# A transformer layer on eight cores: the output bias added by the matrix engine, the last pair's values made in reverse, and two more key groups ahead

## The chip, the cores and the metric

The kernel runs on the eight cores of one Trainium2 chip. Time is device time in microseconds of the slowest core. The cores don't exchange data: each has one quarter (1024) of the tokens of one of two sequences as its own, and makes keys and values of all 4096 tokens of its sequence itself.

## What is computed

The reference, cut to what matters here:

```python
x = x + attn(layernorm(x))      # x: (2, 4096, 2048)
x = x + ffn(layernorm(x))
# attn: q, k, v = h @ Wq + bq, h @ Wk + bk, h @ Wv + bv   (64-wide heads, 32 of them)
#       softmax(q k^T / sqrt(32)) v, heads joined, @ Wo + bo
# ffn:  silu(h @ Wg^T) * (h @ Wu^T), @ Wd^T; weights are integers less 128, times a scale per row
```

## The kernel before

All stages run in one program. `S` and `L` are offsets of the on-chip memory, and many tiles share bytes with tiles of other stages.

**Start (33 steps).** A block of 128 tokens of x (1 MiB) is loaded by SyncE (SP) into one of four buffers `xst`, once GpSimd has finished with the buffer's last block. VectorE takes the statistics (L977 to L981), ScalarE makes the scale and shift (L791 to L797), GpSimd writes the normalized block `xn` (L327), TensorE (PE) turns it (L570) and ScalarE copies it to `lnxT` (L804). The five small parameter loads (L431 to L435) stand ahead of x in SP's queue, and GpSimd's four weight loads (`wkb`, `wvb`, `wqb`, `wk1`, 1 MiB each, cast to bf16) are issued at once (L307 to L310). After each four blocks PE makes a group: 16 matmuls that give keys, values or queries of 512 tokens for one pair of heads. `STAGE_A` lists which group (kind, pair, tile) or norm item ("n") follows which step. The items after step 32 are k7, v7 of pair 0, k3 of pair 1, the norm item n1, then k4 and k5 of pair 1. The largest norms of keys and queries bound the scores: VectorE's maximum goes through memory (`normD`, `nbc`: SP's `bound`, L449), and ScalarE and VectorE make `biasP`, without which no exponential starts.

**Attention (384 visits).** 16 pairs of heads, two halves of 512 own tokens each, 12 visits j = 0 to 11 a half: visit V is (p, h, j) with V = 24p + 12h + j. `NB` gives 3 or 2 blocks of 128 keys a visit (2 at j = 2, 3, 7, 8), `B0` the first block: 0, 3, 6, 8, 10, 13, 16, 19, 21, 23, 26, 29. In a visit PE makes the scores (L646, L648; once ScalarE is through with the last visit's), ScalarE the exponentials `ptA`, `ptB` (L871), VectorE sums them in `acc` (L1103), and PE multiplies the last visit's with the values (L601, L603). Behind it PE works on a piece of a group for a later pair: `PIECE` gives 16 matmuls or 8 a visit, `RING` the order of the groups (k 0 to 7, q 0 and 1, v 0 to 7 of pair 1, then of pair 2, ...). 24 visits carry 18 groups, exactly one pair. `AHEAD` is how many key groups of pair 1 are made in the start already: 6. All groups use one PSUM bank, 7: the first matmul of a group waits until ScalarE has copied the last one out (L832), which it does at the start of the visit behind the one that ended it. That copy first waits, for keys of pair p >= 2, until pair p - 2 has scored the blocks that it overwrites (`scored`, L819 to L823), since the keys have two buffers, and for values until `vt`, one of three, has been transposed into `vc` by SP (L446). Own groups end at visit 351 here.

**Output projection.** 16 output parts of 15 matmuls each (pairs 0 to 14, one tile of 128 tokens by 512 columns, `out_part`, L614) are laid on the visits 360 to 380, in bank 7 again. VectorE adds each to the residual tile `res` (L1073) once GpSimd has added the output bias `bob` to that tile (L377). The output weights are cast to bf16 in memory (`woD`, one load a pair, L369). SP loads them (4 MiB, L486) and the features (L490, L497, L502, 128 KiB each) once all groups are done, as their tiles lie on `lnxT`, and the residual tiles (L492, L504). A tail without visits adds pair 15 to the first 1024 columns (`last_pair`, L685) and makes the second 1024 columns (`second_half`, L695, 32 matmuls a tile of 128 tokens), with the second normalization, `turn` and the residual's store beside it. The feed-forward part that follows (L721 on) isn't touched by the change.

## Time and profile before

| | us |
|---|---|
| median of the runs | 2840.42 (2840.08 to 2840.76) |
| the profiled execution | 2839.5 |
| its span, slowest core | 2837.9 |
| spans of the eight cores | 2832.4 to 2837.9 |
| start, up to the first exponential | 0 to 183.4 |
| visits | 183.4 to 1894.2 |
| tail of the output projection | 1894 to about 1987 |
| PE busy over the span | 2639.7 (93%) |
| VectorE, ScalarE, GpSimd busy | 1955.9, 1788.9, 456.4 |

Engines are named PE (TensorE), PEld (its weight loads), DVE (VectorE), ACT (ScalarE), POOL (GpSimd) and SP (SyncE). Busy time is summed over instructions; a matmul is pipelined, so its own time is longer than its distance to the next. PEclk is the granted TensorE clock as a share of full speed. The span runs from the first to the last instruction.

### The profile page before, as it was taken

What the parts mean: (1) busy time and instruction counts of PE and PEld (TensorE: products, weight loads), DVE (VectorE), ACT (ScalarE), POOL (GpSimd) and SP (SyncE); (2) the same over time, 40 slices, a digit from 0 to 9 for tenths busy, and PEclk for the clock granted to TensorE, in tenths of its full rate; (3) what the DMA queues carried; (4) which work ended last, traced back from release to release, by engine and by line L of the source; (5) the groups of instructions that cost most, each with busy time, mean ns of one, the idle gap of its engine ahead of it and who ended that gap; (6) DMA issues with size and microseconds to landing.
All of it is one profiled execution on the core that took longest, in us unless ns stands there. A gap on an engine that the chain in (4) does not pass through costs nothing.

```text
span 2837.9 us, 41661 instructions; the slowest of 8 cores (2832.4 to 2837.9 us)
## 1 busy us (share of the span) xinstructions
PE 2639.7 (93%) x14016; PEld 1067.7 (38%) x14016; DVE 1955.9 (69%) x1935; ACT 1788.9 (63%) x1810; POOL 456.4 (16%) x421
## 2 busy tenths in 40 slices
PE   4889999999999999999999995677999999999998
PEld 3433333333333333333333331224444444444443
...
DMA packets 128863, 210.15 MB, mean 74 GB/s; under 512 B 78480, under 2 KB 88208, under 8 KB 121616
## 3 DMA queue, kind: packets, MB, share of 16 engines
...
## 4 chain that ended last, share of the span: by engine, by line
PE 79%; issue 5%; ACT 5%; DVE 5%; DMA 4%; POOL 1%; SPq 0%; DVEq 0%; ACTq 0%; POOLq 0%
PE PSA L546 29%; PE PSA L723 18%; PE PSA L778 10%; PE PSA L646 9%; PE PSA L601 7%; ACT ptB L871 3%; DVE acc L1103 2%; DMA xst<-xb 2%; PE PSA L698 2%; PE PSA L628 1%; PE PSA L611 1%; ACT ptA L871 1%; DVE stat L977 1%; DMA normD<-nmax 1%; DMA featsD<-ft 1%
## 5 line engine op out<-in xcount | busy, mean ns | idle before, releaser
L1103 DVE TENSOR_TENSOR acc<-acc,ptA 128x1536 f32<-128x1536 f32 (+1 forms) x352 | 586.9, 1667 | 291.4 <-ACT ptA L871 289.0
L871 ACT ACTIVATE ptA<-PSA,biasP 128x1536 bf16<-128x1536 f32 (+1 forms) x384 | 536.8, 1398 | 204.3 <-PE PSA L646 194.6
L1103 DVE TENSOR_TENSOR acc<-acc,ptB 128x1536 f32<-128x1536 f32 (+1 forms) x352 | 598.6, 1701 | 0.1
L871 ACT ACTIVATE ptB<-PSA,biasP 128x1536 bf16<-128x1536 f32 (+1 forms) x384 | 534.8, 1393 | 0.0
L546 PE MATMUL PSA<-lnxT,wvb 128*128 128x512 bf16 x2048 | 472.0, 380 | 0.0
L546 PE MATMUL PSA<-lnxT,wkb 128*128 128x512 bf16 x1920 | 447.0, 384 | 2.3 <-ACT lnxT L804 2.2
L646 PE MATMUL PSA<-qc,kc 64*128 64x512 bf16 x1024 | 288.7, 382 | 84.1 <-ACT ptB L871 71.7
L778 PE MATMUL PSA<-wdb,gu 128*128 128x512 bf16 x1408 | 304.7, 379 | 2.1 <-DVE gu L1148 1.6
L601 PE MATMUL PSA<-ptA,vc 128*64 128x512 bf16 x1024 | 297.0, 392 | 2.4 <-ACT ptB L871 2.4
L603 PE MATMUL PSA<-ptB,vc 128*64 128x512 bf16 x1024 | 297.1, 393 | 0.0
L648 PE MATMUL PSA<-qc,kc 64*128 64x512 bf16 x1024 | 290.6, 384 | 0.0
L546 PEld LDWEIGHTS PSA<-lnxT,wvb 128*128 128x128 bf16 x2048 | 186.5, 98 | 263.6 <-issue 62.4
L546 PEld LDWEIGHTS PSA<-lnxT,wkb 128*128 128x128 bf16 x1920 | 177.8, 99 | 257.6 <-issue 69.7
L723 PE MATMUL PSA<-xS,wS 128*128 128x512 bf16 x1056 | 242.3, 379 | 0.0
L320 POOL TENSOR_TENSOR sq<-kc 128x512 bf16<-128x512 bf16 x128 | 170.3, 1345 | 308.0 <-ACT kc L832 253.9
L885 ACT ACTIVATE wr<-wr,n 128x1024 bf16<-128x1024 bf16 x176 | 199.1, 1145 | 12.6 <-DMA wr<-wu 12.6
L1218 DVE TENSOR_TENSOR tmp<-PSA,sdb 128x512 f32<-128x512 f32 x32 | 22.1, 692 | 262.2 <-PE PSA L778 259.3
L778 PEld LDWEIGHTS PSA<-wdb,gu 128*128 128x128 bf16 x1408 | 137.5, 98 | 169.1 <-issue 3.9
L1138 DVE TENSOR_TENSOR wS<-wr 128x1024 bf16<-128x1024 bf16 x220 | 136.1, 684 | 87.3 <-ACT wr L885 87.3
L646 PEld LDWEIGHTS PSA<-qc,kc 64*128 64x128 bf16 x1024 | 69.1, 94 | 284.0 <-issue 256.1
L963 ACT ACTIVATE wdb<-wdb,n 128x2048 bf16<-128x2048 bf16 x44 | 88.0, 2002 | 130.7 <-DMA wdb<-wd 130.7
L723 PE MATMUL PSA<-xS,wr 128*128 128x512 bf16 x704 | 160.7, 381 | 8.3 <-DVE xS L1115 7.3
(110 smaller groups left out, 2682.6 us busy)
## 6 DMA issues: line engine op xcount, KB each, us to landing
...
```

The costliest lines, as they stand in the source:

```text
L320: g.tensor_tensor(out=sq[:, i * 512:(i + 1) * 512], in0=src[:, c0:c0 + 512], in1=src[:, c0:c0 + 512], op=ALU.mult).then_inc(g_sq, 1)
L546: i = t.matmul(bkf(bank), w[:, m * 128:(m + 1) * 128], lnx[:, 4 * tg:4 * tg + 4, m * 128:(m + 1) * 128], start=(m == 0), stop=(m == 15))
L601: t.matmul(PSA[0:64, 3072:3584], vc[p % 2][:, b * 128:b * 128 + 64], ptA[V % 2][:, s * 512:(s + 1) * 512], start=(b == 0), stop=(b == 31))
L603: k = t.matmul(PSA[64:128, 3072:3584], vc[p % 2][:, b * 128 + 64:(b + 1) * 128], ptB[V % 2][:, s * 512:(s + 1) * 512], start=(b == 0), sto ...
L646: ka = t.matmul(bkf(s), kc[p % 2][0:64, b * 128:(b + 1) * 128], qc[p % 2][0:64, h * 512:(h + 1) * 512], start=True, stop=True)
L648: kb = t.matmul(bkf(3 + s), kc[p % 2][64:128, b * 128:(b + 1) * 128], qc[p % 2][64:128, h * 512:(h + 1) * 512], start=True, stop=True)
L723: k = t.matmul(bkf(bank), w[:, f * 128:(f + 1) * 128], x[:, f * 512:(f + 1) * 512], start=(start and f == 0), stop=(stop and f == 7), skip ...
L778: k = t.matmul(bkf(tt), gu[:, hc * TO + tt * 128:hc * TO + (tt + 1) * 128], wdb[fb % 2][:, i * D + h * 512:i * D + (h + 1) * 512], start=( ...
L871: s.activation(out=pt[V % 2][:, 0:w], in_=PSA[:, bank * 512:bank * 512 + w], func=AF.Exp, bias=biasP[p % 2][:, half:half + 1], scale=1.0). ...
L885: s.activation(out=wr[q % 3][:, 1024 * i:1024 * (i + 1)], in_=wr[q % 3][:, 1024 * i:1024 * (i + 1)], func=AF.Identity, bias=n128[:, :], sc ...
L1103: v.tensor_tensor(out=dst, in0=dst, in1=src, op=ALU.add).then_inc(v_sm, 1)
L1138: v.tensor_tensor(out=ws[:, 1024 * i:1024 * (i + 1)], in0=w[:, x], in1=w[:, y], op=op).then_inc(v_ws, 1)
```

## The change

- The five small loads move behind x's fourth block; x's first block is loaded in four column quarters; GpSimd issues the weight loads behind its blocks 0, 1, 2 and 6; VectorE makes `bqs` at step 4.
- `AHEAD` is 8; the norm item goes ahead of k3, and k6, k7 of pair 1 are made in the start; VectorE's `product(0)` and `negative(0)` stand behind the copies of k5 and k6.
- The values of pair 15 are made from tile 7 down to 0. Groups end at visit 348.
- Output parts hold pairs 0 to 13 and the bias. They start at visit 349: eight parts at visits 349 to 359, the other eight at 364 to 379 in pieces of 8 and 7 matmuls. Token tiles come in the order 4 to 7, 0 to 3.
- The bias is split by GpSimd into three bf16 parts (`b_hi`, `b_mid`, `b_lo`, four rows each) that three small DMAs put in rows 0 to 11 of `b3`; `sel` picks the rows, and one matmul adds 512 columns of it (`bias`). GpSimd's eight additions to `res` are gone.
- SP loads the output weights behind the transposition of v6, the features of pairs 0 to 13 in one DMA behind v4, residual tile 4 behind v2, and the other seven tiles behind `bound(15)`.
- The output weights are cast two loads a pair in pairs 0 to 7.
- `last_pairs` adds pairs 14 and 15; that of tile 7 comes a tile earlier; the second half begins with its bias.

```diff
@@ -30,7 +30,14 @@
...
-AHEAD = 6
+AHEAD = 8
...
+def vorder(p):
+    return range(8) if p < NP - 1 else range(7, -1, -1)
@@ -44,11 +51,12 @@
...
-STAGE_A[32] = [("k", 0, 7), ("v", 0, 7), ("k", 1, 3), ("n", 0, 1), ("k", 1, 4), ("k", 1, 5)]
+STAGE_A[32] = [("k", 0, 7), ("v", 0, 7), ("n", 0, 1), ("k", 1, 3), ("k", 1, 4), ("k", 1, 5), ("k", 1, 6),
+               ("k", 1, 7)]
...
-         for it in [("k", p, g) for g in range(8)] + [("q", p, g) for g in range(2)] + [("v", p, g) for g in range(8)]
+         for it in [("k", p, g) for g in range(8)] + [("q", p, g) for g in range(2)] + [("v", p, g) for g in vorder(p)]
@@ -87,14 +95,23 @@
...
+NO = NP - 2
+LAST_GROUP = max(v for v in range(NVIS) if PIECES[v])
 OUTS = {}
 _o, _m = 0, 0
-for _v in range(NVIS - 24, NVIS):
-    if _o < 16:
-        _m1 = min(15, _m + PIECE[_v % 12])
+for _v in range(LAST_GROUP + 1, NVIS):
+    if _o < 16 and not NVIS - 24 <= _v < NVIS - 20:
+        _m1 = min(NO + 1, _m + (PIECE[_v % 12] if _v < NVIS - 24 else 8))
         OUTS[_v] = (_o, _m, _m1)
-        _o, _m = (_o + 1, 0) if _m1 == 15 else (_o, _m1)
+        _o, _m = (_o + 1, 0) if _m1 == NO + 1 else (_o, _m1)
 assert _o == 16
+def out_tile(o):
+    return (o // 2 + 4) % 8, o % 2
@@ -304,10 +326,11 @@
...
-        g.dma_start(out=wkb[:, :], in_=wk[0][:, :]).then_inc(d_wk, 16)
-        g.dma_start(out=wvb[:, :], in_=wv[0][:, :]).then_inc(d_wv, 16)
-        g.dma_start(out=wqb[:, :], in_=wq[0][:, :]).then_inc(d_wq, 16)
-        g.dma_start(out=wk1[:, :], in_=wk[1][:, :]).then_inc(d_wk1, 16)
+        g.wait_ge(g_set, 9)
+        g.tensor_tensor(out=sel[:, :], in0=identb[:, 0:4], in1=identb[:, 4:8], op=ALU.add).then_inc(g_set, 1)
+        g.wait_ge(g_set, 10)
+        g.tensor_tensor(out=sel[:, :], in0=sel[:, :], in1=identb[:, 8:12], op=ALU.add).then_inc(g_set, 1)
         def square(p, unit, i):
@@ -326,6 +349,15 @@
...
+            if n == 0:
+                g.dma_start(out=wkb[:, :], in_=wk[0][:, :]).then_inc(d_wk, 16)
+            elif n == 1:
+                g.dma_start(out=wvb[:, :], in_=wv[0][:, :]).then_inc(d_wv, 16)
+            elif n == 2:
+                g.dma_start(out=wqb[:, :], in_=wq[0][:, :]).then_inc(d_wq, 16)
+            elif n == 6:
+                g.dma_start(out=wk1[:, :], in_=wk[1][:, :]).then_inc(d_wk1, 16)
             if n == 15:
@@ -365,17 +397,32 @@
...
-            if h == 1 and j == 5:
-                g.dma_start(out=woD[p // 8][:, p % 8, :], in_=wo[p // 8][:, p % 8, :]).then_inc(d_wc, 16)
-            if p == NP - 2 and h == 1 and j == 5:
-                g.wait_ge(t_pr, MADE[-1])
-                g.dma_start(out=bob[:, :], in_=bo.ap().unsqueeze(0).partition_broadcast(128)).then_inc(d_bo, 16)
-        g.wait_ge(d_bo, 16)
-        for i in range(8):
-            g.wait_ge(d_res[i], 16)
-            g.tensor_tensor(out=res[:, i * D:(i + 1) * D], in0=res[:, i * D:(i + 1) * D], in1=bob[:, :],
-                            op=ALU.add).then_inc(g_bo, 1)
+            if j == 5 and p < 8:
+                i = 2 * p + h
+                g.dma_start(out=woD[i // 8][:, i % 8, :], in_=wo[i // 8][:, i % 8, :]).then_inc(d_wc[i // 8], 16)
+            if p == NP - 2 and h == 1 and j == 1:
+                g.wait_ge(t_pr, MADE[IDX[("q", NP - 1, 1)]])
+                g.dma_start(out=b4[:, :], in_=bo.ap().rearrange("(g c) -> g c", c=512)).then_inc(d_bo, 16)
+                g.wait_ge(d_bo, 16)
+                g.tensor_copy(out=b_hi[:, :], in_=b4[:, :]).then_inc(g_bo, 1)
+                g.wait_ge(g_bo, 1)
+                g.tensor_tensor(out=b4[:, :], in0=b4[:, :], in1=b_hi[:, :], op=ALU.subtract).then_inc(g_bo, 1)
+                g.wait_ge(g_bo, 2)
+                g.tensor_copy(out=b_mid[:, :], in_=b4[:, :]).then_inc(g_bo, 1)
+                g.wait_ge(g_bo, 3)
+                g.tensor_tensor(out=b_lo[:, :], in0=b4[:, :], in1=b_mid[:, :], op=ALU.subtract).then_inc(g_bo, 1)
+                g.wait_ge(t_n, 3 * NP - 1)
+                g.memset(b3[0][:, :], 0.0).then_inc(g_b3, 1)
+                g.wait_ge(g_b3, 1)
+                g.wait_ge(g_bo, 4)
+                for i, part in enumerate((b_hi, b_mid, b_lo)):
+                    g.dma_start(out=b3[0][4 * i:4 * i + 4, :], in_=part[:, :]).then_inc(d_b3, 16)
+                g.wait_ge(v_kq, 3 * NP)
+                g.wait_ge(d_b3, 48)
+                g.tensor_copy(out=b3[1][:, :], in_=b3[0][:, :]).then_inc(g_b3, 1)
         def gate_or_up(q):
@@ -456,12 +497,28 @@
...
+        def own(i):
+            e.dma_start(out=res[:, i * D:(i + 1) * D], in_=xb[i * 128:(i + 1) * 128, :]).then_inc(d_res[i], 16)
         for n in range(33):
             if n < 32:
                 if n >= 4:
                     e.wait_ge(g_nx, n - 3)
-                e.dma_start(out=xst[n % 4][:, :], in_=xb[n * 128:(n + 1) * 128, :]).then_inc(d_x[n % 4], 16)
+                if n == 0:
+                    for c in range(4):
+                        e.dma_start(out=xst[0][:, 512 * c:512 * (c + 1)],
+                                    in_=xb[0:128, 512 * c:512 * (c + 1)]).then_inc(d_x0, 16)
+                else:
+                    e.dma_start(out=xst[n % 4][:, :], in_=xb[n * 128:(n + 1) * 128, :]).then_inc(d_x[n % 4], 16)
+                if n == 3:
+                    e.dma_start(out=bqr[:, :], in_=bq[:, :]).then_inc(d_set, 16)
+                    e.dma_start(out=bks[:, :], in_=bk[:, :]).then_inc(d_set, 16)
+                    e.dma_start(out=bvs[:, :], in_=bv[:, :]).then_inc(d_set, 16)
+                    e.dma_start(out=sgc[:, :], in_=sg[:, :]).then_inc(d_set, 16)
+                    e.dma_start(out=suc[:, :], in_=su[:, :]).then_inc(d_set, 16)
@@ -470,8 +527,27 @@
             r = ends(V - 1)
             if r is not None and RING[r][0] == "v":
                 values(RING[r])
+                if RING[r] == ("v", NP - 1, 6):
+                    e.wait_ge(t_pr, MADE[r])
+                    e.wait_ge(d_wc[0], 16 * 8)
+                    e.dma_start(out=wob[0][:, :], in_=woD[0].rearrange("r c x -> r (c x)")).then_inc(d_wo[0], 16)
+                if RING[r] == ("v", NP - 1, 4):
+                    e.wait_ge(t_pr, MADE[r])
+                    e.wait_ge(d_ft[0], 16 * NO)
+                    e.wait_ge(d_ft[1], 16 * NO)
+                    e.dma_start(out=featsT[:, 0:NO * TO].rearrange("p (q t) -> p q t", t=TO),
+                                in_=featsD.ap()[0:NO].rearrange("q p t -> p q t")).then_inc(d_fl[0], 16)
+                if RING[r] == ("v", NP - 1, 2):
+                    e.wait_ge(t_pr, MADE[r])
+                    own(4)
             if h == 1 and j == 4 and p < NP - 1:
                 bound(p + 1)
+                if p == NP - 2:
+                    e.wait_ge(t_pr, MADE[-1])
+                    for i in (5, 6, 7, 0, 1, 2, 3):
+                        own(i)
             ps = V // 12
@@ -479,32 +555,14 @@
                 if q // 2 < NP - 1:
                     e.dma_start(out=featsD[q // 2][:, (q % 2) * 512:(q % 2 + 1) * 512],
                                 in_=ft[q % 2][:, :]).then_inc(d_ft[q % 2], 16)
-            if p == NP - 2 and h == 1 and j == 5:
-                e.wait_ge(t_pr, MADE[-1])
-                e.wait_ge(d_wc, 16 * 16)
-                e.dma_start(out=wob[0][:, :], in_=woD[0].rearrange("r c x -> r (c x)")).then_inc(d_wo[0], 16)
-            if p == NP - 2 and h == 1 and j == 7:
-                e.wait_ge(d_ft[0], 16 * 15)
-                for q in range(NP - 1):
-                    e.dma_start(out=featsT[:, q * TO:q * TO + 512], in_=featsD[q][:, 0:512]).then_inc(d_fl[0], 16)
-                for i in range(4):
-                    e.dma_start(out=res[:, i * D:(i + 1) * D], in_=xb[i * 128:(i + 1) * 128, :]).then_inc(d_res[i], 16)
             if p == NP - 1 and h == 0:
-                if j == 0:
-                    e.wait_ge(d_ft[1], 16 * 14)
-                    for q in range(NP - 2):
-                        e.dma_start(out=featsT[:, q * TO + 512:(q + 1) * TO],
-                                    in_=featsD[q][:, 512:1024]).then_inc(d_fl[1], 16)
                 if j == 7:
+                    e.wait_ge(d_ft[0], 16 * 15)
                     e.wait_ge(d_ft[1], 16 * 15)
                     q = NP - 2
-                    e.dma_start(out=featsT[:, q * TO + 512:(q + 1) * TO], in_=featsD[q][:, 512:1024]).then_inc(d_fl[2], 16)
-                    for i in range(4, 8):
-                        e.dma_start(out=res[:, i * D:(i + 1) * D], in_=xb[i * 128:(i + 1) * 128, :]).then_inc(d_res[i], 16)
-                    e.dma_start(out=wol[:, :], in_=woD[0][:, 7, 1024:2048]).then_inc(d_wo[1], 16)
+                    e.dma_start(out=featsT[:, q * TO:(q + 1) * TO], in_=featsD[q][:, :]).then_inc(d_fl[1], 16)
+                    e.wait_ge(d_wc[1], 16 * 8)
                     for c in (0, 8):
@@ -590,10 +648,11 @@
...
-            if h == 0:
+            if h == 0 and (p < NP - 1 or j == 0):
+                last = (B0[j] + NB[j] - 1) // 4 if p < NP - 1 else 0
                 for back in (2, 1, 0):
-                    n = V_NUM[("v", p, (B0[j] + NB[j] - 1) // 4)] - back
+                    n = V_NUM[("v", p, last)] - back
@@ -604,6 +663,10 @@
...
+        def bias(dst, g, start, stop):
+            return t.matmul(dst, sel[:, g:g + 1].broadcast_to([128, 128]), b3[g // 2][:, :], start=start, stop=stop)
         def denominators(ps):
             t.wait_ge(v_tot, 2 * ps + 2)
@@ -613,23 +676,21 @@
...
-            tt, cb = o // 2, o % 2
+            tt, cb = out_tile(o)
             if m0 == 0:
                 if o:
                     t.wait_ge(v_op, o)
                 else:
                     t.wait_ge(*copied(RING[-1]))
                     t.wait_ge(d_wo[0], 16)
-                    t.wait_ge(d_fl[0], 16 * 15)
-                if o == 8:
-                    t.wait_ge(d_fl[1], 16 * 14)
-                    t.wait_ge(d_fl[2], 16)
-            for fi in range(m0, m1):
-                k = t.matmul(bkf(7), featsT[:, fi * TO + tt * 128:fi * TO + (tt + 1) * 128],
-                             wob[0][:, fi * TO + cb * 512:fi * TO + (cb + 1) * 512],
-                             start=(fi == 0), stop=(fi == NP - 2))
-            if m1 == NP - 1:
-                k.then_inc(t_op, 1)
+                    t.wait_ge(d_fl[0], 16)
+            for fi in range(m0, min(m1, NO)):
+                t.matmul(bkf(7), featsT[:, fi * TO + tt * 128:fi * TO + (tt + 1) * 128],
+                         wob[0][:, fi * TO + cb * 512:fi * TO + (cb + 1) * 512], start=(fi == 0), stop=False)
+            if m1 == NO + 1:
+                if o == 0:
+                    t.wait_ge(d_b3, 48)
+                bias(bkf(7), cb, False, True).then_inc(t_op, 1)
         for V, (p, h, j) in enumerate(VISITS):
@@ -682,26 +743,32 @@
...
-        def last_pair(tt):
+        def last_pairs(tt):
             if tt:
                 t.wait_ge(v_or, tt)
-            fi = NP - 1
-            for nh in range(2):
-                k = t.matmul(bkf(4 + nh), featsT[:, fi * TO + tt * 128:fi * TO + (tt + 1) * 128],
-                             wol[:, nh * 512:(nh + 1) * 512], start=True, stop=True)
+            for fi in (NP - 2, NP - 1):
+                for nh in range(2):
+                    k = t.matmul(bkf(4 + nh), featsT[:, fi * TO + tt * 128:fi * TO + (tt + 1) * 128],
+                                 wob[0][:, fi * TO + nh * 512:fi * TO + (nh + 1) * 512],
+                                 start=(fi == NP - 2), stop=(fi == NP - 1))
             k.then_inc(t_or, 1)
         def second_half(tt, quarters):
+            if quarters[0] == 0:
+                for nh in range(2):
+                    bias(bkf(2 * (tt % 2) + nh), 2 + nh, True, False)
             for fi in quarters:
                 for nh in range(2):
                     k = t.matmul(bkf(2 * (tt % 2) + nh), featsT[:, fi * TO + tt * 128:fi * TO + (tt + 1) * 128],
                                  wob[1][:, fi * TO + nh * 512:fi * TO + (nh + 1) * 512],
-                                 start=(fi == 0), stop=(fi == 15))
+                                 start=False, stop=(fi == 15))
             return k
         early, late = [0, 1, 2, 3, 8, 9, 10, 11], [4, 5, 6, 7, 12, 13, 14, 15]
-        t.wait_ge(d_wo[1], 48)
+        t.wait_ge(d_wo[1], 32)
+        t.wait_ge(d_fl[1], 16)
+        t.wait_ge(g_b3, 2)
         for tt in (0, 1):
             if tt == 0:
                 t.wait_ge(s_ln, 2 * NP)
@@ -710,11 +777,15 @@
         t.wait_ge(v_op, 16)
         t.wait_ge(d_wo[2], 32)
         for tt in range(8):
-            last_pair(tt)
+            if tt < 7:
+                last_pairs(tt)
             if tt >= 2:
                 t.wait_ge(v_oe, tt - 1)
                 second_half(tt, early)
@@ -1038,8 +1114,11 @@
...
                 r += 1
-        product(0)
-        negative(0)
+                if it == ("k", 1, 5):
+                    product(0)
+                elif it == ("k", 1, 6):
+                    negative(0)
@@ -1067,14 +1146,16 @@
...
-            tile = res[:, (o // 2) * D + (o % 2) * 512:(o // 2) * D + (o % 2 + 1) * 512]
+            tt, cb = out_tile(o)
+            tile = res[:, tt * D + cb * 512:tt * D + (cb + 1) * 512]
             v.wait_ge(t_op, o + 1)
-            v.wait_ge(g_bo, o // 2 + 1)
+            if cb == 0:
+                v.wait_ge(d_res[tt], 16)
             v.scalar_tensor_tensor(out=tile, in0=bkf(7), scalar=0.0, in1=tile, op0=ALU.add,
```

## Rows read from the trace of the kernel before

**Rows 1.** Windows: us, PE, PEld, DVE, ACT, POOL busy, PEclk, DMA share, GB/s
```profile
core 3 of [0, 1, 2, 3, 4, 5, 6, 7], span 2837.9 us
...
1592.79:1644.73 51.94, 50.36 (x280) 18.39 (x278) 40.31 (x33) 39.93 (x38) 4.92 (x5) 1.00 0.19 26
1644.73:1697.13 52.40, 50.69 (x286) 18.48 (x284) 43.56 (x31) 39.70 (x36) 9.92 (x7) 1.00 0.13 24
1702.23:1754.68 52.45, 29.40 (x156) 8.56 (x154) 35.23 (x29) 32.07 (x28) 1.07 (x2) 0.74 0.60 140
1754.68:1842.09 87.41, 59.40 (x269) 19.82 (x269) 69.37 (x36) 33.84 (x27) 42.85 (x8) 0.81 0.51 160
1842.09:1894.20 52.11, 41.58 (x237) 14.74 (x233) 42.98 (x36) 33.84 (x27) 0.00 (x0) 1.00 0.00 1
1910.12:1968.00 57.88, 55.91 (x319) 27.69 (x318) 40.36 (x59) 33.77 (x42) 13.15 (x6) 1.00 0.33 132
```

**Rows 2.** Windows of the start, the same columns
```profile
45.00:75.00 30.00, 28.38 (x207) 15.76 (x205) 24.88 (x51) 18.27 (x36) 15.15 (x8) 1.00 0.91 259
75.00:137.00 62.00, 55.87 (x421) 32.17 (x422) 51.73 (x104) 38.81 (x76) 37.24 (x22) 0.94 0.99 281
```

**Rows 3.** Timeline, start and duration in us: accumulations, and GpSimd's bias additions
```profile
1635.09 1.75 DVE L1103 TENSOR_TENSOR acc<-acc,ptB 128x1536 f32<-128x1536 f32 x1
...
1775.25 6.07 DVE L1103 TENSOR_TENSOR acc<-acc,ptB 128x1536 f32<-128x1536 f32 x1
...
1764.75 20.93 POOL L377 TENSOR_TENSOR res<-res,bob 128x2048 f32<-128x2048 f32 x4 [49.38 <-DMA res<-xb]
```

**Rows 4.** Timeline: feature loads of SP, and VectorE's wait for nbc
```profile
1737.28 0.16 DVE L1018 TENSOR_REDUCE kq<-nbc 128x2 f32<-128x4 f32 x1 [9.30 <-DMA nbc<-normD]
...
1749.41 6.93 SPq L490 DMA_DIRECT2D featsT<-featsD  x15
```

**Rows 5.** Timeline: the start, and the turn to the attention
```profile
3.39 52.16 SPq L464 DMA_DIRECT2D xst<-xb  x12
...
14.93 2.47 DVE L977 BATCH_NORM_STATS2 stat<-xst 128x6 f32<-128x512 f32 x4 [8.71 <-DMA xst<-xb]
...
169.22 0.40 PE L555 MATMUL PSA<-sq,ones 128*32 128x512 bf16 x4
...
183.06 0.17 DVE L1025 TENSOR_SCALAR biasP<-kq 128x2 f32<-128x2 f32 x1 [0.70 <-ACT kq L840]
...
186.50 0.58 PE L646 MATMUL PSA<-qc,kc 64*128 64x512 bf16 x1 [4.47 <-ACT ptB L871]
```

**Rows 6.** Timeline: ScalarE and PE at visits j = 7 to 11 of a second half
```profile
1624.81 0.69 ACT L832 ACTIVATE kc<-PSA,bks 128x512 bf16<-128x512 f32 x1 [1.41 <-PE PSA L546]
1625.39 1.11 ACT L871 ACTIVATE ptA<-PSA,biasP 128x1024 bf16<-128x1024 f32 x1
...
1628.43 1.11 ACT L871 ACTIVATE ptA<-PSA,biasP 128x1024 bf16<-128x1024 f32 x1 [0.92 <-PE PSA L646]
...
1636.59 1.54 ACT L871 ACTIVATE ptA<-PSA,biasP 128x1536 bf16<-128x1536 f32 x1
...
1640.61 1.54 ACT L871 ACTIVATE ptA<-PSA,biasP 128x1536 bf16<-128x1536 f32 x1 [1.05 <-PE PSA L646]
...
1632.11 3.63 PE L546 MATMUL PSA<-lnxT,wkb 128*128 128x512 bf16 x16
...
1639.71 0.37 PE L646 MATMUL PSA<-qc,kc 64*128 64x512 bf16 x1 [0.61 <-ACT ptB L871]
```

**Rows 7.** The chain of waits: start, us, what; a transfer and what waited for it
```profile
1715.95 14.45 DMA normD<-nmax
...
1731.83 17.52 DMA featsD<-ft
```

**Rows 8.** Timeline: the tail, one tile of PE and VectorE's last pair of additions
```profile
1920.03 7.07 PE L698 MATMUL PSA<-wob,featsT 128*128 128x512 bf16 x32
...
1967.76 2.34 DVE L1122 SCALAR_TENSOR_TENSOR res<-PSA,res 128x1024 f32<-128x1024 f32 x2
```

More of the change, by code:

```diff
@@ L239, in build @@
     g_set, d_set, v_set = sem("g_set"), sem("d_set"), sem("v_set")
-    d_x = [sem("d_x%d" % i) for i in range(4)]
+    d_x, d_x0 = [sem("d_x%d" % i) for i in range(4)], sem("d_x0q")
     v_st, s_sc, g_nx, t_tr, s_tr = sem("v_st"), sem("s_sc"), sem("g_nx"), sem("t_tr"), sem("s_tr")
@@ L441, in values @@
             e.wait_ge(*copied(it))
-            if p >= 2 and tg == 0:
+            if p >= 2 and tg == vorder(p)[0]:
                 e.wait_ge(t_av, 24 * (p - 1))
@@ L557, in unit @@
             k.then_inc(done, 1)
-        t.wait_ge(g_set, 9)
+        t.wait_ge(g_set, 11)
         r = 0
@@ L717, in tensor @@
             second_half(tt, late).then_inc(t_om, 1)
+            if tt == 6:
+                last_pairs(7)
             if tt >= 2:
@@ L965, in vector @@
     def vector(v):
-        v.wait_ge(d_set, 80)
-        v.tensor_scalar(out=bqs[:, :], in0=bqr[:, :], scalar1=INVS, scalar2=0.0, op0=ALU.mult,
-                        op1=ALU.add).then_inc(v_set, 1)
-        v.wait_ge(v_set, 1)
         def statistics(n, src, done, ones):
@@ L1030, in vector @@
             if n < 32:
-                v.wait_ge(d_x[n % 4], 16 * (n // 4 + 1))
-                statistics(n, xst[n % 4], v_st, s_sc)
+                if n == 0:
+                    v.wait_ge(d_x0, 64)
+                elif n % 4 == 0:
+                    v.wait_ge(d_x[0], 16 * (n // 4))
+                else:
+                    v.wait_ge(d_x[n % 4], 16 * (n // 4 + 1))
+                statistics(n, xst[n % 4], v_st, s_sc)
+            if n == 4:
+                v.wait_ge(d_set, 80)
+                v.tensor_scalar(out=bqs[:, :], in0=bqr[:, :], scalar1=INVS, scalar2=0.0, op0=ALU.mult,
+                                op1=ALU.add).then_inc(v_set, 1)
+                v.wait_ge(v_set, 1)
             for it in STAGE_A[max(n - 3, 0)] if n < 32 else sum((STAGE_A[m] for m in range(29, 33)), []):
@@ L1076, in vector @@
         for V, (p, h, j) in enumerate(VISITS):
-            if V - 1 in OUTS and OUTS[V - 1][2] == NP - 1:
+            if V - 1 in OUTS and OUTS[V - 1][2] == NO + 1:
                 out_part(OUTS[V - 1][0])
```

18 lines of the change are left out of this document (8 added, 10 removed).

## The prediction

> **What bounds the kernel now.** I read the stages first, as windows of the trace [rows 1, 2], then the timelines at each seam. The page's span is 2837.9 us [rows 1]; the profiled execution took 2839.5 us, 0.9 us below the median of the runs, 2840.42, so I add that 0.9 at the end.
>
> In the attention stage one pair of heads is 24 visits, a half is twelve. In an ordinary half PE is busy 50.36 of 51.94 us [rows 1]: PE sets the pace, because every visit carries 8 or 16 projection matmuls as filler. The last pair is different. Its first half takes 87.41 us, its second 52.11 us, and the stretch from visit 349 to 360, where the filler has run out, takes 52.45 us with PE busy 29.40 [rows 1]. So about 35 us are lost in one half against the other. Two things eat them: GpSimd adds the output bias to the residual tiles from 1764.75 us [rows 3], and during it a VectorE accumulation that otherwise takes 1.75 us took 6.07 us [rows 3]; and the first output parts wait, since their feature tiles are issued only at 1749.41 us [rows 4]. Behind VectorE wait bank 7 and so PE.
>
> **The change, part by part.**
>
> (1) Start. Today the first statistics begin at 14.93 us [rows 5], the x block sharing the DMA engines with four weight loads of 1 MiB. From 75 to 137 us the DMA share is 0.99 at 281 GB/s, from 45 to 75 us 0.91 at 259 [rows 2]: the stage is bound by the transfers, and their bytes don't change. Loading x first can only give what the transfers now leave idle: five small issues ahead of x (the first x issue is at 3.39 us [rows 5]; the five before it take some 0.46 each, 2.3 us), and 0.09 of 30 us = 2.7 us at the most. Bounds: -7 (both, and less clock loss later) and +1 (the weights come late). I take -3.5 us.
>
> (2) The turn to the attention. Today the last key unit is at 169.22 us, its bias is ready at 183.06, and PE starts visit 1 at 186.50 after 4.47 us idle, with scores of 0.58 us in place of 0.37, the lower clock level of 1.2 GHz [rows 5, 6]. The norm item moves one group (3.5 us, one 16-matmul group by the row of 3.56 us net [rows 6]) earlier, and two more groups stand behind it. So PE has five groups, 17.3 us, from the norm item on, against a chain of 183.2 - 169.2 = 14 us: the wait is covered by work. First exponentials come 1.6 us later than today, but two groups (6.9 us) more are done, and visit 2 starts some 0.5 us earlier (no idle, no cold matmuls). I take -0.5 (0 to -3).
>
> (3) The price of the two groups ahead. All later groups move two places forward against the visits. Keys of pair p+2 overwrite the tile that pair p is still scoring, so ScalarE's copy waits on t_sb for the visit that reads the block last. I laid the groups on the visits by the planner's table. Before, every key copy has its last reader three or four visits behind it. After, groups 4, 5 and 6 are copied at the start of visits 7, 9 and 10 of the second half, and their last reader is that same visit: blocks 19, 23 and 27 belong to j = 7, 9, 10. So the copy, which today runs beside the scores, now stands behind them, and the exponentials stand behind the copy. In numbers, on the pair of [rows 6]: at j = 7 the copy moves from 1624.81 to 1625.31 (last score's end 1625.20 plus 0.11), the exponentials by 0.5, the next score by 0.4 us. At j = 9 score start 1631.2, scores end plus latency 0.93, copy at 1632.13, exponentials 1.0 us late, and PE's group, which waits for the copy to empty bank 7, starts at 1632.92 in place of 1632.11: +0.8. At j = 10 the exponential comes at 1638.0 in place of 1636.59, so that the next score is at 1641.12 in place of 1639.71 [rows 6]: +1.4. That visit is already ended by ScalarE today (PE sat idle 0.61 us for ptB [rows 6]), so nothing takes it back, and PE-bound visits follow. Thus 1.4 us a pair, in the 14 pairs whose visits carry keys of p+2: 14 x 1.41 = +19.7 us. Bounds: 0 if the waits hide, 14 x (0.5 + 1.0 + 1.4) = +40.8 if each is passed on in full. I take 19.7.
>
> (4) Visits 340 to 360. The last values are made from tile 7 down, and SP now puts 4 MiB of output weights behind the transposition of v6, 3.5 MiB of features behind v4 and 1 MiB of residual behind v2, all in its own queue. Today's rows show what a big load does to what is behind it: the feature store right behind the 4 MiB took 17.52 us, and normD behind a transposition, beside the 1 MiB bias broadcast, 14.45 [rows 7]. I lay them on today's times: visit 336 is at 1644.73 [rows 1], and the visits with filler follow at 3.0 to 5.1 us, so that 341, 346 and 349 come at 1667.3, 1689.1 and 1702.2. The 4 MiB goes at about 1669 us, lands 1687; v5's transposition and the store of pair 13 land at 1689; SP waits for that store, so the features go at 1690 and land at some 1705; v3's transposition goes behind them, about 1707. ScalarE may copy v2 only when v5 is transposed (1688.4 against 1689.5: +1.5 us) and v0 only when v3 is (1703 against 1707: +4). The residual tile 5 comes some us late for its output part: +1. In return normD no longer stands behind the bias broadcast and the late values; the wait of 9.30 us for nbc [rows 4], of which 7.2 us reached the visits, goes. The eleven visits carry 15 output matmuls in place of nothing; a second half with such filler ran in 52.11 us against 51.94 with groups [rows 1], so they cost what ordinary visits do: 47.3 us in place of 52.45, -5.2. Together +6.5 - 5.2 = +1.3 us. Bounds: -5 (the queue is never late) to +12 (it is late by a landing more).
> The Trainium skill (DMA: Bandwidth & Descriptors, "Queues, rings and completion order") says that SP's transfers share one ring on each engine, consumed in order; by that rule v5 and v3 wait as reckoned, and without it the term would be -5.2. The 17.52 us agree with it.
>
> (5) The last pair. No bias adds stand beside it, the tiles are there, and the remaining eight output parts lie in halves of 8 and 7 matmuls on 16 visits. An 8-matmul visit of three blocks takes 4.02 us (1640.61 - 1636.59) and one of two blocks 3.04 (1628.43 - 1625.39) [rows 6], up to 3.4 where PE is slow; both are ScalarE's pace. A half is 8 x 4.02 + 4 x 3.2 = 45 us. Where an output part begins, PE waits for VectorE to empty bank 7: some 0.55 us, four times a half, 2.2 us. Two halves: 94.4, and 2.5 us for the clock, since four visits have no filler and today the granted clock was 0.74 in such a stretch [rows 1]. So 97 us in place of 87.41 + 52.11 = 139.5: -42.5 us. Bounds: -47 (no bank wait, full clock) to -30 (12 us more of waits in visits 360 to 367).
> The Trainium skill (SBUF — State Buffer, "Who interferes with whom") has a VectorE instruction with two SBUF inputs and a GpSimd one that reads SBUF exclude each other for a whole instruction. The 6.07 us fit it. It speaks against the change in one place: the bias is now split by a handful of small GpSimd operations at visits 349 and 355; by the rule they hold VectorE for at most their own few us there, which would make the sum about 1 us larger.
>
> (6) The bias on PE. In the output parts the bias matmul takes the place of the 15th pair: 16 matmuls for 16, nothing. Pair 14 and the bias of the second half come into the tail: 16 + 16 matmuls of 0.215 us (7.07 us over 32 [rows 8], less the overlap) = +6.9 us, and the tail is PE's: busy 55.91 of 57.88 us [rows 1]. VectorE today takes both halves of tile 7 at its end in 2.34 us [rows 8]; with the first half ready a tile earlier 1.2 us of it go.  Net +5.7 (4 to 8). GpSimd's split and its three small DMAs start at about 1683 us and are wanted at 1707: hidden by 20 us; if not, visit 349 waits.
> Loading the cast output weights in the first eight pairs, two a pair, costs nothing: a half runs at a DMA share of 0.19 [rows 1].
>
> Sum: -3.5 - 0.5 + 19.7 + 1.3 - 42.5 + 5.7 = -19.8. 2839.5 - 19.8 = 2819.7, and with the 0.9 **2820.6 us**.
>
> **The rivals.**
> A, the copies' waits hide: PE still has its groups, and ScalarE is idle 1.05 us before the exponential at 1640.61 [rows 6]. Against it, that idle time is itself the round trip to PE. Then the 19.7 go: 2800.9 us.
> B, slower: the waits of the three copies are passed on in full, because each also holds back the group on bank 7 and the next score. Place: j = 7, 9, 10 of 14 second halves; price 2.9 us a pair, 40.8 in place of 19.7, +21.1 to the sum: 2841.7 us, above 2840.42. It decides from 2.8 us a pair. For it: bank 7 has a single buffer. Against: at j = 7 and 9 PE's own work ends within 0.3 us of ScalarE's, and takes up what is common.
> C, the queue: transpositions behind 8.5 MiB hold ScalarE and PE a landing more, at visits 346 and 349 and for nbc at 355: +12 us, 2833 us. For it: 17.52 us for 128 KiB. Against: 22 us of visits lie between the loads.
> D, the change doesn't do what it says: visits 360 to 367 stay slow from late residual tiles and a low clock, half of the 35 us stays: 2838 us. Against: with neither adds nor late tiles the second half runs at 52.11.
>
> **How the numbers follow.** The forecast 0.60, A 0.15, B 0.06, C 0.12, D 0.07. The range reaches from A's neighbourhood, 2803, to D's, 2838; outside are most of A's lower part and B. A difference under 2% (57 us) is about what a measurement of this kernel can't tell from no change; only every gain at its best bound and no cost at all (-58 us) would pass it: faster 0.01; slower by over 2% needs +57: 0.01; within 0.98.
>
> **What would show it.** Step 3: in the second halves ScalarE's kc copies at j = 7, 9, 10 start after the last score, and a pair takes 105.8 in place of 104.3 us. If pairs stay at 104.3, rival A. Step 5: visits 360 to 384 in 97 us, no VectorE accumulation above 2 us. Step 4: vt copies at 346 and 349 that wait for a transposition. Step 6: a tile of the tail takes 9.1 us. Step 1: first statistics at about 8 us, last transposition of x 2 to 5 us earlier. The forecast is wrong if the last pair stays over 110 us or a pair costs over 2.5 us more.

## The result and the profile after

The kernel after takes 2831.16 us in the median of its runs, the kernel before 2840.48 beside it; the ratio is 0.9954 (0.9942 to 0.9966). The median still holds executions in which some cores were disturbed, the ratio leaves them out: 0.9954 x 2840.5 = 2827.4 us. So it is a gain, as the whole interval lies below 1, of about half a percent. The profiled execution took 2825.77 us, 13.7 less than the one before (2839.5). It is taken apart here by the starts of ScalarE's exponentials `ptA`, one a visit (L871 before, L942 after), on core 3, the slowest in both profiles.

| stretch | before | after | change | predicted |
|---|---|---|---|---|
| span's start to visit 3 (1, 2) | 197.87 | 192.69 | -5.2 | -4.0 |
| visit 3 to 336 (3) | 1446.86 | 1469.25 | +22.4 | +19.7 |
| visit 336 to 360 (4) | 109.95 | 113.76 | +3.8 | +1.3 |
| visit 360 to 383 (5) | 135.53 | 94.65 | -40.9 | -42.5 |
| from there to the end (6) | 949.3 | 955.4 | +6.1 | +5.7 |
| sum | 2839.5 | 2825.8 | -13.7 | -19.8 |

The stretches of [rows 1] again, in windows of after (us, PE, PEld, DVE, ACT, POOL busy, PEclk, DMA share, GB/s): a pair, the half from visit 336, 348 to 360, the halves of the last pair:

```profile
core 3 of [0, 1, 2, 3, 4, 5, 6, 7], span 2824.2 us
...
1555.99:1661.94 105.95, 101.29 (x564) 36.93 (x564) 84.56 (x63) 79.50 (x74) 15.44 (x12) 1.00 0.16 30
1661.94:1714.62 52.68, 50.69 (x286) 18.52 (x284) 45.50 (x31) 39.72 (x36) 19.44 (x15) 1.00 0.52 163
1714.62:1775.70 61.08, 51.34 (x272) 18.27 (x270) 44.11 (x40) 34.84 (x30) 1.49 (x1) 0.94 0.50 151
1775.70:1826.01 50.31, 37.02 (x194) 11.51 (x192) 40.31 (x32) 33.86 (x28) 0.00 (x0) 0.86 0.13 50
1826.01:1874.50 48.49, 34.53 (x192) 10.94 (x188) 41.23 (x33) 33.86 (x27) 0.00 (x0) 0.89 0.00 0
```

The last pair's slow half fell from 87.41 to 50.31 us. A pair in the middle costs 105.95 us in place of 104.34, and there is a new hole: visits 348 to 360 hold 272 matmuls and still take 61 us.

**The copies.** ScalarE's copies of keys, grouped by line (count | busy us, mean ns | idle us before them and what ended it), before and after, and the waits that hold them after (us in total, times, longest):

```profile
L832 ACT ACTIVATE kc<-PSA,bks 128x512 bf16<-128x512 f32 x114 | 78.4, 687 | 109.5 <-PE PSA L546 109.3 <-issue 0.2
```

```profile
L903 ACT ACTIVATE kc<-PSA,bks 128x512 bf16<-128x512 f32 x112 | 77.0, 688 | 125.4 <-PE PSA L709 64.4 <-PE PSA L604 61.1
```

```profile
ACT kc L903 <- PE PSA L709: 64.4, 42, 1.9
```

Before, the copies waited for their own groups alone (L546). After, 42 of them, three for each of 14 pairs, wait for L709, the scores that still read the tile. Timeline of after, start and duration, at visits j = 7, 9 and 10 of a second half; first ScalarE, then PE:

```profile
1640.94 0.69 ACT L903 ACTIVATE kc<-PSA,bks 128x512 bf16<-128x512 f32 x1 [1.93 <-PE PSA L709]
1641.53 1.11 ACT L942 ACTIVATE ptA<-PSA,biasP 128x1024 bf16<-128x1024 f32 x1
...
1647.78 0.69 ACT L903 ACTIVATE kc<-PSA,bks 128x512 bf16<-128x512 f32 x1 [0.81 <-PE PSA L709]
1648.37 1.53 ACT L942 ACTIVATE ptA<-PSA,biasP 128x1536 bf16<-128x1536 f32 x1
...
1653.22 0.69 ACT L903 ACTIVATE kc<-PSA,bks 128x512 bf16<-128x512 f32 x1 [1.89 <-PE PSA L709]
1653.81 1.53 ACT L942 ACTIVATE ptA<-PSA,biasP 128x1536 bf16<-128x1536 f32 x1
```

```profile
1641.88 1.89 PE L604 MATMUL PSA<-lnxT,wkb 128*128 128x512 bf16 x8 [0.30 <-ACT kc L903]
...
1648.72 3.61 PE L604 MATMUL PSA<-lnxT,wkb 128*128 128x512 bf16 x16 [0.50 <-ACT kc L903]
...
1654.16 1.89 PE L604 MATMUL PSA<-lnxT,wkb 128*128 128x512 bf16 x8 [0.30 <-ACT kc L903]
...
1656.92 0.37 PE L707 MATMUL PSA<-qc,kc 64*128 64x512 bf16 x1 [0.87 <-ACT ptB L942]
```

The copy waits 1.93 us where it waited 1.41 [rows 6]; PE's group, which needs the bank that the copy empties, waits 0.30 to 0.50 us where nothing waited.

**The new hole.** Visit 353 takes 13.18 us, 4.02 before. SP's transfers of after, the chain of waits at visit 353, and the two waits there in the timeline:

```profile
1685.94 0.44 SPq L535 DMA_DIRECT2D wob<-woD  x1
1689.66 1.33 SPq L487 DMA_TRANSPOSE vc<-vt  x1
...
1702.12 0.39 SPq L540 DMA_DIRECT2D featsT<-featsD  x1
1702.60 9.79 SPq L487 DMA_TRANSPOSE vc<-vt  x2
1712.48 0.53 SPq L502 DMA_DIRECT2D res<-xb  x1
1714.23 6.73 SPq L487 DMA_TRANSPOSE vc<-vt  x2
1728.70 0.33 SPq L495 DMA_DIRECT2D normD<-nmax  x1
1733.55 0.32 SPq L497 DMA_DIRECT2D nbc<-normD  x1
```

```profile
1728.70 4.79 DMA normD<-nmax
...
1733.96 8.87 DMA res<-xb
...
1742.92 0.70 DVE res L1154
...
1743.76 5.68 PE PSA L688 x14
```

```profile
1742.92 0.69 DVE L1154 SCALAR_TENSOR_TENSOR res<-PSA,res 128x512 f32<-128x512 f32 x1 [5.71 <-DMA res<-xb]
...
1743.76 5.68 PE L688 MATMUL PSA<-wob,featsT 128*128 128x512 bf16 x14 [5.76 <-DVE res L1154]
```

Residual tile 5 is issued only behind `bound(15)`, at 1733.96, and lands 8.87 us later. VectorE stands 5.71 us for it, PE 5.76 us for bank 7, and then PE's 14 matmuls take 5.68 us at a granted clock of 0.55, nearly the lower level; 14 of another part took 3.18 us at 1733.08, one visit earlier, at 1.00. All eight cores show this visit, at 7.95 to 15.83 us.

**Start and tail.** The timeline of after at the turn (compare [rows 5]) and in the tail (compare [rows 8]):

```profile
9.40 0.69 DVE L1043 BATCH_NORM_STATS2 stat<-xst 128x6 f32<-128x512 f32 x1 [9.40 <-DMA xst<-xb]
...
160.34 0.40 PE L613 MATMUL PSA<-sq,ones 128*32 128x512 bf16 x4
160.67 17.44 PE L604 MATMUL PSA<-lnxT,wk 128*128 128x512 bf16 x80
...
175.73 0.17 DVE L1091 TENSOR_SCALAR biasP<-kq 128x2 f32<-128x2 f32 x1
...
180.02 1.54 ACT L942 ACTIVATE ptA<-PSA,biasP 128x1536 bf16<-128x1536 f32 x1 [4.40 <-PE PSA L707]
```

```profile
1902.25 0.59 PE L668 MATMUL PSA<-b3n,sel 128*128 128x512 bf16 x2
1902.68 7.07 PE L763 MATMUL PSA<-wob,featsT 128*128 128x512 bf16 x32
...
1911.35 0.59 PE L668 MATMUL PSA<-b3n,sel 128*128 128x512 bf16 x2
...
1954.73 2.34 DVE L1203 SCALAR_TENSOR_TENSOR res<-PSA,res 128x1024 f32<-128x1024 f32 x2
```

80 matmuls, five groups, run behind the norm unit without a gap, and the bias is there 4.1 us before the first exponential. In the tail a tile takes 1911.35 - 1902.25 = 9.10 us, the bias matmuls (0.59 us) among them.

### The profile page after: what moved, and what is told of

It is laid out like the page before. It is cut to its first block, busy times and chain, and to the rows that moved or that the text cites. A ratio compares the mean times of both kernels' runs of the same rounds, so it can differ in the third digit from the quotient of the medians.

```text
span 2824.2 us, 41671 instructions; the slowest of 8 cores (2808.6 to 2824.2 us)
## 1 busy us (share of the span) xinstructions
PE 2641.7 (94%) x14048; PEld 1069.3 (38%) x14048; DVE 1946.1 (69%) x1937; ACT 1786.2 (63%) x1808; POOL 438.2 (16%) x424
## 4 chain that ended last, share of the span: by engine, by line
PE 79%; ACT 6%; issue 6%; DVE 5%; DMA 2%; POOL 1%; ACTq 0%; DVEq 0%; SPq 0%; POOLq 0%
PE PSA L604 30%; PE PSA L794 18%; PE PSA L849 11%; PE PSA L707 9%; PE PSA L660 6%; ACT ptB L942 4%; DVE acc L1184 3%; PE PSA L763 2%; ACT ptA L942 1%; DMA xst<-xb 1%; PE PSA L688 1%; DVE stat L1043 1%; PE PSA L674 1%; ACT kc L903 1%; POOL xn L350 0%
## 5 line engine op out<-in xcount | busy, mean ns | idle before, releaser
L1184 DVE TENSOR_TENSOR acc<-acc,ptA 128x1536 f32<-128x1536 f32 (+1 forms) x352 | 571.5, 1624 | 319.5 <-ACT ptA L942 317.3
L942 ACT ACTIVATE ptA<-PSA,biasP 128x1536 bf16<-128x1536 f32 (+1 forms) x384 | 536.6, 1397 | 175.2 <-PE PSA L707 173.9
L942 ACT ACTIVATE ptB<-PSA,biasP 128x1536 bf16<-128x1536 f32 (+1 forms) x384 | 535.0, 1393 | 0.0
L709 PE MATMUL PSA<-qc,kc 64*128 64x512 bf16 x1024 | 289.0, 383 | 0.0
L343 POOL TENSOR_TENSOR sq<-kc 128x512 bf16<-128x512 bf16 x128 | 177.5, 1401 | 473.1 <-PE PSA L613 298.3
## 6 DMA issues: line engine op xcount, KB each, us to landing
res<-xb SPq DMA_DIRECT2D x8, 1024.0 KB, 15.6
```

The costliest lines, as they stand in the source:

```text
L343: g.tensor_tensor(out=sq[:, i * 512:(i + 1) * 512], in0=src[:, c0:c0 + 512], in1=src[:, c0:c0 + 512], op=ALU.mult).then_inc(g_sq, 1)
L709: kb = t.matmul(bkf(3 + s), kc[p % 2][64:128, b * 128:(b + 1) * 128], qc[p % 2][64:128, h * 512:(h + 1) * 512], start=True, stop=True)
L942: s.activation(out=pt[V % 2][:, 0:w], in_=PSA[:, bank * 512:bank * 512 + w], func=AF.Exp, bias=biasP[p % 2][:, half:half + 1], scale=1.0). ...
L1184: v.tensor_tensor(out=dst, in0=dst, in1=src, op=ALU.add).then_inc(v_sm, 1)
```

## The experiments

Theory T: the pairs' price is three copies behind scores; the last pair's gain is the missing GpSimd additions; tile 5's place in SP's queue makes the new hole. The rival to each stands in the expectations.

**e1_keys_alone**: the kernel before with two groups ahead and the new turn, nothing else.

```diff
-AHEAD = 6
+AHEAD = 8
-STAGE_A[32] = [("k", 0, 7), ("v", 0, 7), ("k", 1, 3), ("n", 0, 1), ("k", 1, 4), ("k", 1, 5)]
+STAGE_A[32] = [("k", 0, 7), ("v", 0, 7), ("n", 0, 1), ("k", 1, 3), ... ("k", 1, 6), ("k", 1, 7)]
```

> The kernel before with AHEAD 8 and the new order at the turn, nothing else. Theory (copies of keys 4, 5, 6 wait for the scores of their own visit): a pair takes 105.9 us in place of 104.3, 14 pairs, +22 us; two visits at the end without a group, -1.3; the turn 0: 2861 us. Rival (the extra time of a pair in the changed kernel comes from the two output-weight casts a pair or from something else of the change): pairs stay at 104.3 and the time at 2839 us.

Ratio 1.0051 (1.0014 to 1.0087), profiled 2852.98 us. Visits 3 to 336 take 1469.31 us, +22.45 against before, as in after (+22.39): the price belongs to this edit alone. The total is 8 us below what was expected (6 by the ratio): visits 348 to 360 take 50.40 us in place of 57.55, as `nbc` is there in time, and 360 to 372 take 83.00 in place of 87.41. The groups end three visits earlier, so part of the price comes back where the old kernel waited for `nbc`.

**e2_queries_first**: after, with the order of the groups in a pair changed, two groups still ahead. A copy of q0 needs only the scores of the old first half. The load of `wqb` moves forward as well, from the start of the second half to visit 6 of the first (not in the lines shown).

```diff
-         for it in [("k", p, g) for g in range(8)] + [("q", p, g) for g in range(2)] +
+         for it in [("q", p, 0)] + [("k", p, g) for g in range(8)] + [("q", p, 1)] +
-                    s.wait_ge(t_sb, 24 * (p - 1))
+                    s.wait_ge(t_sb, 24 * (p - 1) if tg else 24 * (p - 2) + 12)
```

> The changed kernel with the group of queries 0 ahead of the keys in each pair's order, its copy waiting only for the half that reads it, and the load of wqb moved from the first visit of the second half to the seventh visit of the first. Each key copy then has its last reader at least one visit behind it. Theory (copies): pairs back at 104.3 us, -22 us, 2805 us. Rival (the two groups ahead cost otherwise): pairs stay near 105.9 and the time at 2827 us. Third: wqb comes late and a visit of each second half waits for it, over 2827 us.

Ratio 0.9894 (0.9838 to 0.995), profiled 2806.47 us. A pair takes 104.37 us. The copies of keys no longer wait for scores, by the same grouped row as above:

```profile
L903 ACT ACTIVATE kc<-PSA,bks 128x512 bf16<-128x512 f32 x112 | 76.9, 687 | 91.6 <-PE PSA L604 91.4 <-issue 0.2
```

The gain is 14 x 1.59 = 22 us and arrives at visit 348 (1714.62 becomes 1687.56, 27 us with a start that lies 4.8 us earlier on this core). Of it 5.8 us go again at visit 353, which now takes 18.96 us in place of 13.18:

```profile
1721.31 0.69 DVE L1154 SCALAR_TENSOR_TENSOR res<-PSA,res 128x512 f32<-128x512 f32 x1 [11.16 <-DMA res<-xb]
```

**e3_tile5_early**: after, with residual tile 5 issued behind tile 4.

```diff
                     own(4)
+                    own(5)
-                    for i in (5, 6, 7, 0, 1, 2, 3):
+                    for i in (6, 7, 0, 1, 2, 3):
```

> The changed kernel with residual tile 5 loaded behind tile 4 (both behind the values of tile 2), not behind normD and nbc. Theory (the 13.18 us between the exponentials of visits 353 and 354 are VectorE's wait for tile 5 and the low clock after it): that distance is about 5 us, the total 8 us less, 2819 us. Rival (the queue is full, tile 6 or the transposition of the values is late in its place): the stall moves to visit 349 or 355, the total within 3 us of 2827.

Ratio 0.9926 (0.9904 to 0.9949), profiled 2822.17 us. On all eight cores visit 353 is back at 4.87 or 4.88 us, so tile 5's place is its cause. Against after, the ratios differ by 0.0028, some 8 us, the mean span of the eight cores by 5.7 (2818.4 to 2812.7), and the two profiled times by only 3.6. The slowest core here stands 2.0 us later at visit 3 than after's, and visits 348 and 349 take 4.2 us more on it: on three of the eight cores, the slowest among them, ScalarE's copy of v0 waits for v3's transposition behind the 3.5 MiB of features. That core's timeline of ScalarE, and the chain of waits that leads there:

```profile
1716.58 1.54 ACT L943 ACTIVATE ptA<-PSA,biasP 128x1536 bf16<-128x1536 f32 x1 [0.47 <-PE PSA L708]
...
1723.73 0.69 ACT L904 ACTIVATE vt<-PSA,bvs 128x512 bf16<-128x512 f32 x1 [3.69 <-DMA vc<-vt]
1724.31 1.53 ACT L943 ACTIVATE ptA<-PSA,biasP 128x1536 bf16<-128x1536 f32 x1
```

```profile
1693.17 12.57 DMA featsD<-ft
...
1705.81 0.39 SPq L540
...
1706.29 17.36 DMA vc<-vt
```

The store of 128 KiB lands 12.57 us after its issue behind the 4 MiB, the features can be issued only then, and the transposition right behind them takes 17.36 us; its median over the run is 3.2.

In after one core of eight has this wait (4.10 us, core 0), and it is not the slowest; in e2 one, in e4 two, in e6 four. What decides is how long the large loads take. On all 40 cores of these five kernels the 4 MiB are issued 24.0 us behind visit 336. On the eleven cores that wait, v3's transposition takes 16.5 to 17.7 us, on the other 29 it takes 13.1 to 15.6 and lands before the copy wants it: on after's core 3 14.09 us, landing at 1716.69 for a copy at 1719.03. Why the loads are slower on some cores isn't shown.

**e5_no_bias_adds**: the kernel before without GpSimd's eight additions; the output bias is left out of the result.

```diff
-        for i in range(8):
-            g.wait_ge(d_res[i], 16)
-            g.tensor_tensor(out=res[:, i * D:(i + 1) * D], in0=res[:, i * D:(i + 1) * D], in1=bob[:, :], ...
-            v.wait_ge(g_bo, o // 2 + 1)
+            if o % 2 == 0:
+                v.wait_ge(d_res[o // 2], 16)
```

> The kernel before without GpSimd's eight additions of the output bias (the bias is left out of the result). Theory (these additions hold VectorE's accumulations and so PE): no accumulation above 2 us in the last pair, its first half 62 us in place of 87, total 2815 us. Rival (late features, late residual tiles and the low clock make most of the 35 us): the first half stays above 80 us, total above 2833.

Ratio 0.9916 (0.9889 to 0.9943), profiled 2815.63 us. Visits 360 to 372 take 62.18 us in place of 87.41: 25 of the 37 us that this half gained are the additions. VectorE's accumulations are back at 1.75 us; in before seven of the 22 in this half took over 2 us, and together they were 27.3 us longer. That fits the 25 us. VectorE's wait for the first addition (9.71 us at 1769.36) adds little: here, without the additions, it waits 8.67 us at the same place for PE's late part. The stall that remains is at visit 360, 14.94 us, by the chain of waits:

```profile
1756.82 5.46 DMA featsT<-featsD
...
1762.41 6.25 PE PSA L624 x15
```

Late feature tiles, and then 15 matmuls at a granted clock of 0.53.

**e6_outs_late**: after, with the output parts on the visits 360 to 380, as before.

```diff
-for _v in range(LAST_GROUP + 1, NVIS):
-    if _o < 16 and not NVIS - 24 <= _v < NVIS - 20:
-        _m1 = min(NO + 1, _m + (PIECE[_v % 12] if _v < NVIS - 24 else 8))
+for _v in range(NVIS - 24, NVIS):
+    if _o < 16:
+        _m1 = min(NO + 1, _m + PIECE[_v % 12])
```

> The changed kernel with its 16 output parts on the visits 360 to 380 in pieces of 16 and 8 matmuls, where the kernel before had them. Theory (the lack of filler from 349 costs nothing by itself; ScalarE sets the pace there, and the gain of the last pair is mostly the missing additions): visits 348 to 360 take about 50 us as in e1_keys_alone, visits 360 to 383 take 101 us (50.3 + 44.3 = 94.6 now), so the total is 4 us below the changed kernel, whose visit 353 waits. Rival (the early start of the output parts makes the gain): last pair over 115 us and the total above 2840.

Ratio 0.9971 (0.9929 to 1.0013), profiled 2826.99 us. The last pair up to its last exponential takes 103.8 us in place of 94.65, visits 348 to 360 take 53.67 in place of 61.08. The early start of the parts gains 9.2 us there and gives 7.4 back before; 2.0 us of the 53.67 are the wait for v3's transposition at visit 348, and the four cores without that wait take 50.0 to 51.0. The expectation, 4 us below after, was missed: the profiled time is 1.2 above, by the ratios it is 4.8 above with overlapping intervals. The rival, above 2840, is out. So the early start, as it stands in after, is worth less than these runs can tell.

**e7_start_alone**: the kernel before with the new start alone (x ahead of the small loads, the weight loads behind blocks 0, 1, 2 and 6).

```diff
+                if n == 3:
+                    for tile, src in ((bqr, bq), (bks, bk), (bvs, bv), (sgc, sg), (suc, su)):
+                        e.dma_start(out=tile[:, :], in_=src[:, :]).then_inc(d_set, 16)
...
+            if n == 0:
+                g.dma_start(out=wkb[:, :], in_=wk[0][:, :]).then_inc(d_wk, 16)
```

> The kernel before with the start of the changed one alone (x first, weights behind blocks 0, 1, 2 and 6, small loads behind block 3). Theory: the transfers are saturated from 25 to 137 us, so only what they leave idle comes back: 3 to 5 us at the first exponential, 2836 us. Rival (the first statistics come 5.5 us earlier and all of it is kept, or more): 7 us or more at the first exponential.

Ratio 0.9989 (0.997 to 1.0007), some 3 us, though the interval holds no change too; profiled 2838.11 us. VectorE's first statistics begin at 9.23 us on core 3 (14.93 before), and at visit 3 the eight cores are 5.6 us earlier in the mean (190.9 against 196.5): more than the 3 to 5 us expected, and most of the 6.5 us that the first statistics gained in the mean (15.65 to 9.12). Between the two profiled executions the mean of the spans falls by 6.2 us (2835.5 to 2829.4) and the slowest core by 1.3. Two executions are few for that: in the medians of the runs that the ratio uses, the mean span falls by 5.9 us (2835.8 to 2829.9) and the time by 3.6 (2841.7 to 2838.1). The time is that of the slowest core, and it keeps a part of the gain.

**e4_both**: e2's order, with tiles 5 and 6 issued behind the last transposition of values.

```diff
+                if RING[r] == ("v", NP - 1, 0):
+                    own(5)
+                    own(6)
-                    for i in (5, 6, 7, 0, 1, 2, 3):
+                    for i in (7, 0, 1, 2, 3):
```

> Queries 0 ahead of the keys as in e2_queries_first, and residual tiles 5 and 6 loaded behind the values of tile 0, in the gap of SP's queue ahead of normD (their tiles need the values of tiles 2 and 3 only). Theory: pairs at 104.35 us, no visit from 349 to 359 over 6 us, 348 to 360 in about 53 us in place of 61.08 and 66.86; the time is that of e2_queries_first less its 14 us at visit 353: 2794 us. Rival (the queue is full, as in e3_tile5_early): normD and nbc come late behind the two tiles, the stall moves to visit 355, 2805 us.

Ratio 0.9844 (0.9825 to 0.9864), profiled 2794.71 us: faster than both kernels. A pair takes 104.37 us, visits 348 to 360 take 57.07, 360 to 372 take 48.34. The time is the expected 2794, but not visits 348 to 360, of which 53 us were expected: the wait for v3's transposition (3.67 us, visit 348 takes 7.70) is on this core too. Two of eight have it; the other six take 52.8 to 52.9 us.

## Why the prediction held, and where its steps missed

The time lies in the range, 7 us above the 2820.6 by the ratio and 11 in the median; the sum was -19.8 and the trace shows -13.7.

**(1, 2) Start and turn.** The norm unit of the last keys stands at 160.34 in place of 169.22 (8.9 earlier); it is now one group ahead of its old place (3.5 us), which leaves 5.3 for the start where 3.5 was predicted. On this core nothing is left for the turn's 0.5; e1, which has the turn alone, stands 0.5 earlier at visit 3 in the mean of the eight cores (195.98 against 196.49), less than the cores differ among themselves. Together -5.2 against -4.0. The start was under-sized: it was reckoned from what the transfers left idle, and alone it moves the cores by 5.6 us in the mean. The step also took one core for all: the time got some 3 us of it (e7).

**(3) Copies.** The mechanism held and no other: e1 has it without the rest, e2 removes it without the rest. The term was mis-sized, 1.61 us a pair in place of 1.41. The prediction had the exponentials 0.5, 1.0 and 1.4 us behind their old times at j = 7, 9 and 10, the later delays holding the earlier ones. Measured against before, they are 0.52, 1.04 and 1.60 behind. Up to j = 9 the working holds; then PE's group was to start 0.10 us behind the end of the copy (1632.92 for a copy from 1632.13 of 0.69), and in the rows above it starts 0.25 behind each of the three. That makes the group and the scores of j = 10 1.0 us late in place of 0.8. Rival B, and the upper bound, added up the three delays (2.9 us a pair; 14 times that is 40.6, not 40.8) as if they were separate. Rivals A (pairs at 104.3) and B (2.9 us a pair) are out.

**(4) Visits 340 to 360.** The step that failed. "The residual tile 5 comes some us late for its output part: +1" was 13.18 - 4.02 = +9.2 us at visit 353, 8.3 of them by e3. The waits of ScalarE for transpositions, +1.5 and +4, came to nothing on core 3: visit 346 grew by 0.28, but so it did in e1, which makes the values in the old order, and visit 349 shrank by 0.32. The queue was there, but the loads were shorter than reckoned: the 4 MiB took 15.22 us and not the 18 laid out, so the features went out 40.2 us behind visit 336 in place of 45, and v3's transposition, 14.09 us long, landed 2.3 us before its copy. On other cores and in other kernels it is late (e3, e4). The wait for `nbc` went as predicted: visit 356 fell from 10.60 to 3.28. So the sum is +3.8 for +1.3 with its parts in the wrong places, and that it lies so near is luck. I had counted the tile's own landing, but not that its issue stands in SP's queue behind `normD`, which is ready only at 1728.70, and `nbc`, issued at 1733.55, while PE is through with the part that wants the tile at 1736.5. (Three of the eleven visits, 349 to 351, had pieces of groups before too, and not "nothing".) Rival C, the queue, had the right resource and the wrong transfer.
The Trainium skill (DMA: Bandwidth & Descriptors, "Queues, rings and completion order") has the descriptors of one queue taken in order on each DMA engine's ring; the traces agree, with the 17.36 us of e3 and the 14.09 of after against a median of 3.2. Tile 5 is late in another way: its issue is, by the kernel's own order.

**(5) Last pair.** -40.9 against -42.5. No accumulation in it takes over 1.76 us (6.07 in [rows 3]), and e5, on the kernel before, shows the additions worth 25 us by themselves. Rival D is out. The granted clock, at 0.86 and 0.89, stayed below full, and that has a price: visits 381 and 382, at 0.52, take 4.65 us each in place of the 4.02 of before at 1.00, as scores of 0.58 to 0.63 us stand where they took 0.37. How much of the pair's time is the clock and how much bank 7, I didn't separate.
By the Trainium skill (SBUF — State Buffer, "Who interferes with whom") a GpSimd instruction that reads SBUF and a VectorE one with two SBUF inputs exclude each other; the price that it set on this change, the split of the bias, can be seen. GpSimd and VectorE of after:

```profile
1703.63 2.48 POOL L410 TENSOR_TENSOR b<-b,b_hi 4x512 f32<-4x512 f32 x1
1706.24 1.95 POOL L412 CAST b_mid<-b 4x512 bf16<-4x512 f32 x1
1708.33 2.48 POOL L414 TENSOR_TENSOR b_lo<-b,b_mid 4x512 bf16<-4x512 f32 x1
```

```profile
1703.14 1.96 DVE L1184 TENSOR_TENSOR acc<-acc,ptA 128x1536 f32<-128x1536 f32 x1
1705.02 2.71 DVE L1184 TENSOR_TENSOR acc<-acc,ptB 128x1536 f32<-128x1536 f32 x1
1708.02 1.78 DVE L1184 TENSOR_TENSOR acc<-acc,ptA 128x1536 f32<-128x1536 f32 x1 [0.29 <-ACT ptA L942]
1709.73 2.70 DVE L1184 TENSOR_TENSOR acc<-acc,ptB 128x1536 f32<-128x1536 f32 x1
```

Two accumulations take 2.7 in place of 1.75 us, 2.1 us over all four, and the visits there are no longer for it than in e1, which has no split: VectorE had the time.

**(6) Tail.** +6.1 against +5.7. A tile takes 9.10 us as said, 0.87 more than the 8.23 before, or 7.0 for eight: the matmuls cost the 6.9 reckoned. VectorE's last pair of additions is still one of 2.34 us, so the 1.2 us that were to go didn't. What made up for them, I didn't separate.
